# Delta stage of a hybrid layer stack: keys against keys and queries in one product, the inverse against keys and values in one product, and the rates as one product over all tokens

### What does this kernel compute?

```python
def _deltanet(x, Wq, Wk, Wv, Wb, ln_w, ln_b):          # H = 8 heads of HD = 32
    q = (x @ Wq).reshape(Bb, Ll, H, HD)
    k = (x @ Wk).reshape(Bb, Ll, H, HD)
    k = k / jnp.maximum(jnp.linalg.norm(k, axis=-1, keepdims=True), 1e-12)
    v = jax.nn.silu(x @ Wv).reshape(Bb, Ll, H, HD)
    beta = jax.nn.sigmoid(x @ Wb)
    def step(S, inp):
        qt, kt, vt, bt = inp
        Sk = jnp.einsum('bhk,bhkv->bhv', kt, S)
        S = S + jnp.einsum('bh,bhk,bhv->bhkv', bt, kt, vt - Sk)
        return (S, jnp.einsum('bhk,bhkv->bhv', qt, S))
    ...                                                # scan over the tokens
    return (o - mu) / jnp.sqrt(var + 1e-05) * ln_w + ln_b

x = x + attn_a(_layernorm(x)); x = x + ffn(_layernorm(x))
x = x + _deltanet(_layernorm(x), ...); x = x + ffn(_layernorm(x))
```

### What was edited?

The products of `pairs` put keys and queries side by side as one moving operand of 64 columns (`kq`); those of `apply` have the inverse as the stationary operand and keys and values side by side as the moving one (`kvb`). So w comes out with tokens on the partitions and is turned on VectorE. A bank of `pairs` and `apply` now holds both results of half the chunks (`h`). `rates` multiplies a zero-padded `WB` with all 512 tokens, and VectorE turns the result. The copy of u moves from VectorE to ScalarE. Both schedules are new orders of the steps, in stage 1 with the same steps as before; row 0's `pairs` are followed by 14 FFN items instead of 8, and the last 104 items of the last FFN stay one block.

```diff
-            WKVQ, WB = t("WKVQ", [P, NH, 3 * C]), t("WB", [P, NH, DH])
+            WKVQ, WB = t("WKVQ", [P, NH, 3 * C]), t("WB", [P, NH, P])
...
             XT, KR, VR = (t(n, [P, NH, T]) for n in ("xt_d", "k_raw", "v_raw"))
-            KHT, KB, VB = t("khT", [P, NH, T]), t("kb", [P, NH, T]), t("vb", [P, NH, T])
+            KVB, WN = t("kvb", [P, 2, NH, T]), t("wn", [P, NH, T])
+            KB, VB = KVB[:, 0, :, :], KVB[:, 1, :, :]
+            BR, BX = t("beta_rows", [P, T]), t("beta_turned", [P, DG, DQ])
             SQ, SS = t("sq", [P, NH, T]), t("ss", [P, NH, 2, DG])
             AS, TT = t("as", [P, NH, T]), XT
             BT = [t(f"beta{row}", [P, DG, NH]) for row in range(ROWS)]
...
-            KP, QT, PT, WT = ([t(f"{n}{row}", [P, NH, T]) for row in range(ROWS)] for n in ("kp", "qT", "pT", "wT"))
+            KP, PT, WT = ([t(f"{n}{row}", [P, NH, T]) for row in range(ROWS)] for n in ("kp", "pT", "wT"))
+            KQ = [t(f"kq{row}", [P, 2, NH, T]) for row in range(ROWS)]
+            QT = [KQ[row][:, 1, :, :] for row in range(ROWS)]
...
-                        "rates": [("b", *n)], "pairs": [("a", *n), ("pt", *n)],
-                        "apply": [("w", *n), ("u", *n)]}.get(name, [])
+                        "rates": [("b", *n)], "pairs": [("kq", *n)],
+                        "apply": [("wu", *n)]}.get(name, [])
...
+            def beside(b, g):
+
+                at = 2 * DQ * (g % (DG // 2))
+                return b[:, at:at + 2 * DQ].rearrange("p (s n) -> p s n", s=2)
+
+            def both(b):
+
+                return b[:, :].rearrange("p (g s n) -> p g s n", s=2, n=DQ)
...
-                    def pairs(row, a):
-
+                    def pairs(row, a, h):
+                        if h == 0:
+                            return
                         a_v = a_dram[row].rearrange("(r a g) i j -> r a i g j", r=4, a=NH)
-                        sp.wait_ge(D[row]["as"], a + 1)
+                        sp.wait_ge(D[row]["as"], 2 * a + 2)
...
-                        for g in range(DG):
-                            for k in range(NH):
-                                for r in range(4):
-                                    last = pe.matmul(b[lanes(r), 2 * g:2 * g + 2], XT[:, k, tokens(g)],
-                                                     WB[:, k, 2 * r:2 * r + 2], start=k == 0, stop=k == NH - 1)
+                        for k in range(NH):
+                            last = pe.matmul(b[:, :], WB[:, k, :], XT[:, k, :], start=k == 0, stop=k == NH - 1)
                         last.then_inc(early(row).filled, 1)
 
-                    def pairs(row, a):
...
+                    def pairs(row, a, h):
...
                         pe.wait_ge(D[row]["kht"], a + 1)
                         pe.wait_ge(D[row]["qc"], a + 1)
-                        for name, right in (("a", KHT), ("pt", QT[row])):
-                            b = early(row).take(pe, (name, row, a))
-                            for g in range(DG):
-                                for r in range(4):
-                                    last = pe.matmul(b[lanes(r), tokens(g)], KHT[lanes(r), a, tokens(g)],
-                                                     right[lanes(r), a, tokens(g)], start=True, stop=True)
-                            last.then_inc(early(row).filled, 1)
-
-                    def apply(row, a):
+                        b = early(row).take(pe, ("kq", row, a, h))
+                        for g in range(DG // 2 * h, DG // 2 * (h + 1)):
+                            for r in range(4):
+                                last = pe.matmul(beside(b, g)[lanes(r), :, :], KQ[row][lanes(r), 0, a, tokens(g)],
+                                                 KQ[row][lanes(r), :, a, tokens(g)], start=True, stop=True)
+                        last.then_inc(early(row).filled, 1)
+
+                    def apply(row, a, h):
                         pe.wait_ge(D[row]["tld"], 4 * 16)
...
-                        b = late.take(pe, ("w", row, a))
+                        b = late.take(pe, ("wu", row, a, h))
                         pe.wait_ge(D[row]["kb"], a + 1)
-                        for g in range(DG):
+                        pe.wait_ge(D[row]["vb"], a + 1)
+                        for g in range(DG // 2 * h, DG // 2 * (h + 1)):
                             for r in range(4):
-                                last = pe.matmul(b[lanes(r), tokens(g)], KB[lanes(r), a, tokens(g)],
-                                                 TT[lanes(r), a, tokens(g)], start=True, stop=True)
-                        last.then_inc(late.filled, 1)
-                        b = late.take(pe, ("u", row, a))
-                        pe.wait_ge(D[row]["vb"], a + 1)
-                        for g in range(DG):
-                            for r in range(4):
-                                last = pe.matmul(b[lanes(r), tokens(g)], TT[lanes(r), a, tokens(g)],
-                                                 VB[lanes(r), a, tokens(g)], start=True, stop=True)
+                                last = pe.matmul(beside(b, g)[lanes(r), :, :], TT[lanes(r), a, tokens(g)],
+                                                 KVB[lanes(r), :, a, tokens(g)], start=True, stop=True)
                         last.then_inc(late.filled, 1)
...
                         if g == 0:
                             return
                         if g == 1:
-                            late.wait_empty(pe, ("u", row, NH - 1))
-                            pe.wait_ge(D[row]["wt"], NH)
+                            late.wait_empty(pe, ("wu", row, NH - 1, 1))
+                            pe.wait_ge(D[row]["wt"], 2 * NH)
...
                     def rates(row):
                         b = early(row).wait_fill(act, ("b", row))
-                        act.activation(BT[row][:, :, :].rearrange("p g a -> p (g a)"), b[:, 0:DG * NH], ACT.Tanh, scale=0.5)\
-                           .then_inc(D[row]["bt"], 1)
-                        act.wait_ge(D[row]["bt"], 1)
+                        if row == 1:
+                            act.wait_ge(D[0]["be"], 1)
+                        act.activation(BR[:, :], b[:, :], ACT.Tanh, scale=0.5).then_inc(D[row]["br"], 1)
+                        act.wait_ge(D[row]["br"], 1)
                         act.sem_inc(early(row).empty(("b", row)), 1)
 
...
-                    def apply(row, a):
-                        b = late.wait_fill(act, ("w", row, a))
-                        act.activation(WT[row][:, a, :], b[:, :], ACT.Copy, scale=-1.0).then_inc(D[row]["wt"], 1)
-                        act.wait_ge(D[row]["wt"], a + 1)
-                        act.sem_inc(late.empty(("w", row, a)), 1)
+                    def apply(row, a, h):
+                        b = late.wait_fill(act, ("wu", row, a, h))
+                        if (row, a, h) == (1, 0, 0):
+                            act.wait_ge(D[0]["wt"], 2 * NH)
+                        act.activation(by_chunk(WN[:, a, half(h)]), both(b)[:, :, 0, :], ACT.Copy, scale=-1.0)\
+                           .then_inc(D[row]["wn"], 1)
+                        act.copy(UN[row][:, chunks(h), a, :], both(b)[:, :, 1, :]).then_inc(D[row]["un"], 1)
+                        act.wait_ge(D[row]["wn"], 2 * a + h + 1)
+                        act.wait_ge(D[row]["un"], 2 * a + h + 1)
+                        act.sem_inc(late.empty(("wu", row, a, h)), 1)
 
...
                     def rates(row):
+                        dve.wait_ge(D[row]["br"], 1)
+                        dve.transpose(BX[:, :, :].rearrange("p g n -> p (g n)"), BR[:, :]).then_inc(D[row]["bt"], 1)
                         dve.wait_ge(D[row]["bt"], 1)
-                        dve.tensor_scalar(BT[row][:, :, :], BT[row][:, :, :], 0.5, 0.5, ALU.mult, ALU.add).then_inc(D[row]["be"], 1)
+                        dve.tensor_scalar(BT[row][:, :, :], BX[:, :, 0:NH], 0.5, 0.5, ALU.mult, ALU.add).then_inc(D[row]["be"], 1)
...
-                        dve.transpose(KHT[:, a, :], KP[row][:, a, :]).then_inc(D[row]["kht"], 1)
+                        dve.transpose(KQ[row][:, 0, a, :], KP[row][:, a, :]).then_inc(D[row]["kht"], 1)
...
-                    def pairs(row, a):
-                        b = early(row).wait_fill(dve, ("a", row, a))
+                    def pairs(row, a, h):
+                        b = both(early(row).wait_fill(dve, ("kq", row, a, h)))
                         dve.wait_ge(D[row]["be"], 1)
-                        if row == 1 and a == 0:
+                        if (row, a, h) == (1, 0, 0):
                             dve.wait_ge(D[0]["st"], 8 * 16)
-                        dve.tensor_tensor(by_chunk(AS[:, a, :]), by_chunk(b[:, :]),
-                                          BT[row][:, :, a].unsqueeze(2).to_broadcast([P, DG, DQ]), ALU.mult)\
+                        dve.tensor_tensor(by_chunk(AS[:, a, half(h)]), b[:, :, 0, :],
+                                          BT[row][:, chunks(h), a].unsqueeze(2).to_broadcast([P, DG // 2, DQ]), ALU.mult)\
```

(105 more changed lines are left out.)

30 lines of the change are left out of this document (1 added, 29 removed).

### What did one profiled run look like?

The page is one execution under the profiler, slowest core; times in us unless marked ns, Lnnn a source line. Parts: engine busy times, 40 slices in busy tenths (PEclk is TensorE's granted clock), DMA queues, the critical chain, the costliest instruction groups (busy, mean ns, idle before and its releaser), DMA issues.

```text
span 711.5 us, 17389 instructions; the slowest of 8 cores (701.6 to 711.5 us)
## 1 busy us (share of the span) xinstructions
PE 584.1 (82%) x7558; PEld 361.6 (51%) x7558; DVE 447.2 (63%) x918; ACT 201.3 (28%) x349; POOL 198.5 (28%) x163
## 2 busy tenths in 40 slices
PE   1069988989779999968699998746778799979996
PEld 0056743546445666544456555444434465646564
DVE  1073796779789877774468963346996267853333
ACT  0230162434653223332122321201212122423332
POOL 1003174747743100001422340130113023312322
PEclk9999988989899999988899997855679999999999
DMA  8600000040001111030432220021014011003220
GB/s 213 226 0 1 0 1 0 1 135 0 1 2 62 39 53 60 29 90 2 94 89 65 56 61 4 4 33 34 1 61 107 32 48 34 30 31 111 68 60 29
DMA packets 35550, 35.01 MB, mean 49 GB/s; under 512 B 19601, under 2 KB 25554, under 8 KB 34962
## 3 DMA queue, kind: packets, MB, share of 16 engines
q1 hardware_dynamic: 35474, 33.91, 16.5%
HBM read 30.62 MB, written 3.28 MB: 48 GB/s over the span
## 4 chain that ended last, share of the span: by engine, by line
PE 33%; DVE 12%; issue 5%; DMA 2%; POOL 2%; ACT 1%; SPq 0%; POOLq 0%; DVEq 0%; ACTq 0%
PE bank L365 14%; PE bank L402 7%; PE bank L1532 3%; PE bank L1555 2%; PE bank L1591 1%; DVE fb_h L581 1%; PE bank L1603 1%; POOL fb_hp L485 1%; DVE k_raw L1802 1%; DVE fb_th L572 1%; PE bank L358 1%; PE bank L1543 1%; DVE k_raw L1774 1%; DMA fb_spread<-fb_weights 1%; DVE stats L273 1%
## 5 line engine op out<-in xcount | busy, mean ns | idle before, releaser
L485 POOL TENSOR_TENSOR fb_hp<-fb_h,fb_hp 128x512 f16<-128x512 f32 x54 | 66.2, 1226 | 198.0 <-ACT fb_hp L474 198.0
L402 PE MATMUL bank<-WD,fb_hp 128*128 128x256 f16 x648 | 84.2, 280 | 4.2 <-POOL fb_hp L485 4.0
L402 PEld LDWEIGHTS bank<-WD,fb_hp 128*128 128x128 f16 x648 | 63.4, 101 | 26.7 <-POOL fb_hp L485 10.1
L572 DVE TENSOR_TENSOR fb_th<-fb_th,fb_spread 128x512 f32<-128x512 f32 x48 | 36.3, 756 | 55.7 <-ACT fb_th L466 51.8
L474 ACT CAST fb_hp<-fb_h 128x512 f16<-128x512 f32 x54 | 33.4, 618 | 116.7 <-DVE fb_h L581 112.6
L365 PE MATMUL bank<-fb_xt,WU 128*128 128x512 f16 x216 | 61.2, 421 | 4.3 <-DVE fb_h L581 4.3
L365 PE MATMUL bank<-fb_xt,WG 128*128 128x512 f16 x216 | 58.9, 406 | 0.8 <-DVE fb_xt L502 0.8
L283 POOL TENSOR_TENSOR ve<-ve,consts 128x1 f32<-128x1 f32 (+1 forms) x20 | 13.8, 690 | 149.2 <-DVE ve L278 149.2
L466 ACT ACTIVATE fb_th<-bank,FS 128x512 f32<-128x512 f32 x54 | 37.1, 687 | 58.0 <-PE bank L365 57.9
L581 DVE SCALAR_TENSOR_TENSOR fb_h<-bank,FU,fb_th 128x512 f32<-128x512 f32 x54 | 40.4, 749 | 10.9 <-PE bank L365 9.1
L365 PEld LDWEIGHTS bank<-fb_xt,WU 128*128 128x128 f16 x216 | 21.4, 105 | 32.6 <-issue 7.8
(11 more groups left out here) (309 smaller groups left out, 1140.0 us busy)
## 6 DMA issues: line engine op xcount, KB each, us to landing
fb_spread<-fb_weights SPq DMA_DIRECT2D x48, 256.0 KB, 3.3
up<-fa_weights SPq DMA_DIRECT2D x12, 256.0 KB, 3.1
gate_down<-in_gate SPq DMA_DIRECT2D x1, 2304.0 KB, 14.7
up<-in_up SPq DMA_DIRECT2D x1, 2304.0 KB, 20.0
gate_down<-in_down SPq DMA_DIRECT2D x1, 2304.0 KB, 10.9
X<-in_x SPq DMA_DIRECT2D x2, 512.0 KB, 9.2
WR<-in_w_rkvo SPq DMA_DIRECT2D x1, 1024.0 KB, 9.9
gate_down<-fa_weights SPq DMA_DIRECT2D x4, 256.0 KB, 3.2
```

Of the source, the lines that this page charges most:

```text
L402: last = pe.matmul((YA, YB)[t // 2][:, (t % 2) * C:(t % 2) * C + C], self.hp[:, e % 2, ph, t * P:t * P + P], WD[:, pw, e, :], start=e == 0 ...
L485: eng.tensor_tensor(self.hp[:, e % 2, 1, :], self.h[:, :], self.hp[:, e % 2, 0, :], ALU.subtract)\
L572: dve.tensor_tensor(th, th, self.spread[r % SLOTS], ALU.mult).then_inc(self.s["wd"], 1)
```

### How long did it take before?

| | before |
|---|---|
| time, median of 3 runs (range) | 715.95 us (715.85 to 721.87) |
| the profiled execution's own time | 713.32 us |
| span of its slowest core | 711.5 us |
| TensorE matmul busy | 584.1 us (82%), 7558 records |
| TensorE weight load busy | 361.6 us (51%), 7558 records |
| VectorE busy | 447.2 us (63%), 918 instructions |
| ScalarE busy | 201.3 us (28%), 349 instructions |
| GpSimd busy | 198.5 us (28%), 163 instructions |
| "issue" in the chain that ended last | 5% |
| mean granted clock of TensorE, by core | 0.893 to 0.915 |

### What was predicted before the run?

TensorE's in-order list of small float32 matmuls was taken as the bound; rates 6.5, pairs 10.5 and apply 10.5 us sum to 27.5 us, of which 15 us was counted, giving 701 us, range 691 to 711 us.

### What happened to the run time?

New time over old: 0.957, so faster.

The kernel takes 684.0 us (679.76 to 688.02, 4 runs) where it took 715.97 us: 0.957 of the time (95% interval 0.952 to 0.962), 32 us less. The forecast was 701 us with a range of 691 to 711 us: the direction held, and the gain was about twice the forecast.

The account below looks back on a forecast made before the run.

Parts of the forecast that it names:

- many small matmuls with stands of about 2.2 us between them are the cost there: In rates, pairs and apply, small float32 matmuls cost more than their arithmetic; TensorE stands about 2.2 us every 170 to 200.
- The pace given, 75 records per microsecond: Where the change acts, TensorE's small float32 matmuls are fed at some 75 records per microsecond.
- The sum of 27.5 us on TensorE's list: Savings on TensorE's list from fewer records: rates 6.5 us over both rows, pairs about 10.5 us, apply 10.5 us.
- part of it comes back, 12.5 us: Not all of the 27.5 us reaches the end: VectorE's turns, row 1's chain and stands moving to the recurrence return some.
- a little over half, 15 us: Of the 27.5 us saved on TensorE's list, 15 us was counted as reaching the kernel's end.
- such a gain for row 1: Halving pairs saves more than 10.5 us for row 1, whose stretch has a clock of 0.50; the extra got no number.
- the new orders may misplace FFN items and cost time: Strongest opposite case: FFN items sit badly against longer hops, TensorE idles before row 1's inverse; kernel slower, about 724 us.

### Why was the prediction wrong?

The main cause of the measured 32 us is that the change halves the small matmuls of pairs and apply and nearly removes those of the rates, and that TensorE then hardly stands any more: before, it was idle for about 2 us again and again inside bursts of small matmuls, with no other engine to wait for (stands). With the new products and the old orders the kernel took 693.0 us, 24.6 us less than the kernel before beside it (717.6 us), and the stands fell from 24.3 to 1.4 us (means of the eight cores). With the pairs alone issued as twice as many narrow products in the same places, the kernel took 695.1 us, 11.1 us more than the changed one, and stood 11.7 us more. The rest is the new order of stage 2: with stage 1 alone in its old order the kernel took 683.3 us, 9.7 us less than with both orders old.

- **That many small matmuls with stands of about 2.2 us between them are the cost there: right.** The eight cores of the kernel before stood 24.3 us each in stage 2, and the changed one 4.9 us. The pace given, 75 records per microsecond, was misread: the chain of waits lists only part of the records (161 in row 0's first burst), and the timeline has 213 of them in 2.25 us.
- **The sum of 27.5 us on TensorE's list: right in size, partly by luck.** It priced the pairs at 10.5, apply at 10.5 and the rates at 6.5 us. Between the kernel before and the new products in the old orders, stands and busy time of these steps fell by 12.6, 11.3 and 3.4 us, 27.3 us together. But the sum let stands and records halve alike. The stands of these steps vanished (20.0 to 0 us), while their busy time fell by only a quarter (30.8 to 23.5 us), since a wide record took 15.5 ns and a narrow one 9.9 ns. The two errors cancel. The rates were priced too high because row 1's had no stand before.
- **That part of it comes back, 12.5 us: right in kind, and a little small.** Three causes were named: VectorE's new turns, ahead of the recurrence too, the chain of row 1 through VectorE, GpSimd and DMA, and stands that move to the recurrence. With the new products and the old orders TensorE's waits from 290 us on rose from 26.8 to 40.0 us for VectorE and from 4.0 to 6.8 us for GpSimd, together 16.0 us. It waited longer for the scaled keys (2.7 to 6.2 us) and for the recurrence's state (2.7 to 8.1 us). How much of that the turns cost is not isolated; VectorE's busy time hardly changed (447.2 and 448.3 us). The stands did not move: the recurrence's own fell from 4.3 to 1.4 us.
- **That a little over half, 15 us, is therefore left at the end: this is the step that failed.** It took 12.5 us off and put two gains at nothing. The first lies on TensorE outside the three steps: the busy time of all its other matmuls, the same ones before and after, fell by 8.9 us (549.3 to 540.4 us), and the recurrence's stands by 2.9 us, 11.8 us in all. The granted clock, a mean of 0.904 before and 0.916 with the new products, goes the same way, and a burst of 128 wide records took 3.63 us at 0.50 and 2.00 us at 1.00; no run separates what the clock gave. The forecast named such a gain for row 1 and gave it no number. So 27.3 + 11.8 - 16.0 = 23.1 us were left, and the kernel took 24.6 us less, where 15 us were forecast.
- **That the new orders may misplace FFN items and cost time: the second gain put at nothing.** The order of stage 2 is worth 9.7 us on top of the new products (693.0 to 683.3 us). It took away the waits that came back: those for VectorE fell from 40.0 to 22.4 us. With narrow products both orders together cost 8 us (717.6 to 726.0 us): the order fits the products it was written for. Stage 1's order gave nothing that shows: with it undone alone the kernel took 683.3 us against 684.0 us.

So 24.6 us from the products and 9.7 us from stage 2's order make the 32 us and a little more, within the spread of the runs. A forecast of 716.0 - 24.6 us would have been 691.4 us, inside the range; the gains put at nothing and the order together put the time below it. How the 24.6 us divide between the three products is less sure. Issued narrow again one at a time, the pairs cost 11.1 us, apply 10.2 us and the rates 4.0 us against the changed kernel, but that was measured on another chip, and by the ratios to the kernel before there they cost about 8, 7 and under 1 us.

### What carries over to other kernels?

Where an in-order TensorE runs bursts of hundreds of tiny matmuls, look in the timeline for idle times named "issue" and count them: fewer and wider matmuls are worth those stands, even where the arithmetic is the same. The stands need not halve with the matmuls: two bursts of 128 wide records, with larger matmuls between them, had none, where the 512 narrow ones had three. Ask also what the engine next in line will do: here part of the gain came back as waits for VectorE until the order of the steps was changed as well. An order of work belongs to the durations it was written for, so judge a change of order together with the change of work, in both combinations.

### What did the runs show of the hardware?

The traces point to TensorE's instruction fetch as what it stands for. The instruction queue q8 of the kernel before moved 59 packets, 0.97 MB, so 16.4 KB each; matmul and weight-load records together are 2 x 7558 = 15116, which is 256.2 for each packet. After it is 12060 records to 47 packets, 256.6 each. The kernels with one product narrow again have 51 packets. The instruction queue's row of the kernel with narrow pairs:

```profile
q8 instruction: 51, 0.84, 0.5%
```

The stands also lie 128 matmul records apart, half of 256. TensorE's timeline of row 0's pairs in the kernel before:

```profile
344.55 1.40 PE L1555 MATMUL bank<-qT,khT 32*32 32x32 f32 x88 [2.23 <-issue]
345.88 1.46 PE L402 MATMUL bank<-WD,fb_hp 128*128 128x256 f16 x6
347.13 1.76 PE L365 MATMUL bank<-fb_xt,WG 128*128 128x512 f16 x6
348.82 0.43 PE L1555 MATMUL bank<-khT 32*32 32x32 f32 x27
350.35 1.02 PE L1555 MATMUL bank<-khT 32*32 32x32 f32 x99 [1.09 <-issue]
```

From stand to stand that is 88 + 6 + 6 + 27 = 127 records, and from 350.35 us to the next stand 128. In the kernel with narrow pairs it is 93 + 6 + 6 + 23 = 128 and then 127. The place is the same on every core, whatever the time: in row 0's rates of the kernel before the last 43 of the 256 records follow the stand on all eight cores, though the stands end anywhere from 317.4 to 324.7 us.

Row 0's rates and pairs in the kernel before had stands that began at 321.84, 342.33, 349.26 and 351.62 us; in each case one q8 packet had begun or was beginning, in the half microseconds that start at 321.0, 341.5, 348.0 and 351.5 us, and the stand ended about 2 to 3 us after that. As an estimate, a block of 128 narrow matmul records takes 1.3 us (126 took 1.25 us), and the last packets there were 3.5 us apart (348.0, 351.5, 355.0). That the engine waits for the block itself is inferred from these counts and times, and no run isolated it.

The Trainium skill's page "Runtime: NRT & Kernel Launch" states in its section "Instruction fetch mechanics" that each engine's instructions are streamed in 16 KiB blocks of 256 and that crossing a block's end is "mostly hidden". The trace agrees on the block (16.4 KB and 256 records a packet). It doesn't on the hiding in dense bursts of small matmuls, if the stands are what they seem: 24.3 us stood open in stage 2 of the kernel before.

The first burst of a step ran through more than 128 records before it stood: 213 records in the rates of the kernel before, and 163, 193 and 200 in the three kernels with narrow pairs, rates or apply. The timelines of the last two, narrow apply (L1592) and narrow rates (L1567):

```profile
528.32 2.66 PE L1592 MATMUL bank<-kvb,xt_d 32*32 32x32 f32 x200 [2.29 <-DMA xt_d<-t_scratch]
532.48 1.07 PE L1592 MATMUL bank<-kvb,xt_d 32*32 32x32 f32 x56 [1.49 <-issue]
```

```profile
322.19 1.83 PE L1567 MATMUL bank<-xt_d,WB 128*32 128x32 f32 x193
326.42 0.75 PE L1567 MATMUL bank<-xt_d,WB 128*32 128x32 f32 x63 [2.40 <-issue]
```
